# Two-layer pre-norm decoder on eight cores: self attention scores in four row tiles, turned values in the second self attention, loads reordered

## Chip, cores and metric

The kernel runs on the 8 cores of one Trainium2 chip, one batch row on each; nothing is exchanged between cores. The metric is the device time in microseconds of the slowest core, the median of several runs.

## What is computed

Each core has x of 100 tokens by 256 channels and a context of 361 positions by 192 channels. Six residual steps follow each other, each on the layer norm of x:

```
x = x + L0_attn(ln(x))        # 16 heads of 16, softmax(q k^T / 4) v, no output projection
x = x + L0_xattn(ln(x), ctx)  # 16 heads over the 361 context positions, output projection Wo
x = x + L0_ffn(ln(x))         # shared expert + 16 routed experts, top 4 of 16 in 2 of 4 groups
x = x + L1_attn(ln(x))        # 16 heads, causal, biases bq bk bv bo, output projection Wo
x = x + L1_xattn(ln(x), ctx)  # one head of 256 over the context
x = x + L1_ffn(ln(x))         # 8 experts of width 704, top 2
```

Everything is float32 to the reader. The kernel computes the large products in parts: a weight is split into a rounded part and a rest, and three products take the place of one.

## The kernel before

**Engines and order.** Each engine has its own program, and semaphores tie them together. TensorE (PE) multiplies, VectorE (DVE) does the layer norms, the softmax maxima and the residual sums, ScalarE (ACT) does exponentials, evacuations of PSUM and the rounding of weights, GpSimd (POOL) subtracts to get the rests of the weights (`rests`, L361 to L372, the subtraction at L371), and SyncE (SP) starts nearly all DMAs. Every engine works strictly in the order of its program, so the order written out by hand is the schedule. x passes through six layer norms (L652 to L681): statistics on DVE (L657 to L661), the inverse deviation on POOL (`inverse_deviation`, L344 to L346), the normed x on DVE (L671), two transposes on PE (L1009) and their evacuation by ACT (L447) and DVE (L681).

**Loads.** SP starts x, ctx, wkv0, wq0, wo0 and the mask (L283 to L288), then the first chunk of the feed-forward weights (`load_chunk`, L290 to L296), then the copies of the split keys `kS` between the parts of SBUF (L305), chunk 1, small tensors, chunk 2 and the weights of layer 1 (L308 to L319). ACT's queue starts wqkv0, ident, hmask and causal (L433 to L436). Chunks of the second feed-forward start once x has passed the cross attention (L321), the last eight when a product of the same region is done (L331).

**First self attention (s = 0).** While nothing is loaded PE runs 8 products of zeros (`keep_warm(8, 0)`, L1090, product at L1004). After the layer norm (L1009) PE makes four projections (L1037 to L1041, product at L1019), keys and queries of the heads 0 to 7 and 8 to 15. The keys are staged for the scores: `kst` holds for each head all 128 channels with those of the other seven heads masked to zero (DVE at L706 or L708 for the heads 0 to 7; ACT copies the other keys to `k1`, L466, and POOL stages them, L357). A score product then has 128 rows and 400 columns, four heads (L1051). The softmax takes the maximum and subtracts on DVE (L715, L717), the exponential is ACT's (L478), PE turns the probabilities (L1059), ACT evacuates them (L482), and PE multiplies with the values and a column of ones (L1066), so that o comes out by token with the sums. DVE takes the reciprocal of 16 sums a token (L739) and multiplies (L742).

Between these products stand the context keys (`x0_keys`, L1096 to L1105) and `keep_warm` products. ACT evacuates the first context keys at L500 before `evac(2)`, then rounds four pieces of chunk 0 (L504, the rounding at L457) and then evacuates the second half (L507, L500); DVE takes their rest (L692) between the statistics and the normed x of the next layer norm (L758). The cross attention's first score product is at L1148.

**First feed-forward.** POOL's pieces `own[0]` are split around the inverse deviation of the layer norm ahead of it (L408 to L412): two pieces before it, then the rest of them and four of the second feed-forward. Three further pieces (`DVE_STAGE2`, L249) are DVE's and stand between the last `turned_rest` steps (L953 to L960); the rest of the last turned hidden block is L946.

**Second self attention (s = 1).** PE computes the query-key product of layer 1's cross attention (`query_keys(0, 2)`, L1295) and its row product (L1301) before the layer norm. The causal mask is added by one product ahead of each score product (L1050). ACT rounds three pieces (L485) between the query evacuations and the first exponential. `attn_tok` is turned by two PE transposes (L1312), evacuated by ACT (L631), and projected with `wo1` (L1318); DVE adds the result to x (L750).

## Time and profile before

| | us |
|---|---|
| three runs | 156.33, 156.88, 157.0; median 156.88 |
| the profiled execution | 155.69 |
| its span, slowest core (core 6) | 153.9 |
| spans of the cores 0 to 7 | 153.5, 152.1, 153.8, 151.0, 153.3, 152.1, 153.9, 151.0 |

Busy shares on core 6: PE 90%, POOL 69%, ACT 61%, DVE 55%. The profile is of one execution; the rows of the next-but-one section are from core 6 unless another core is named. In a row of the timeline the columns are the start in us from the span's start, the duration in us, the engine, the line of the kernel, the operation, output<-input, the shapes, the count, and in brackets the idle time of the engine ahead of it with what ended it. A merged row covers several instructions.

### The profile page before, as it was taken

How to read it: one execution, taken by the hardware profiler on the slowest of the kernel's cores; microseconds unless marked ns; L12 is line 12 of the kernel's file. 1: busy time of each engine (PE TensorE's matmuls, PEld its weight loads, DVE VectorE, ACT ScalarE, POOL GpSimd, SP SyncE). 2: the span in 40 equal slices, each digit the busy share in tenths (PEclk: the TensorE clock that was granted, in tenths of full speed). 3: DMA queues.
4: the chain of work that ended last, by engine and by line, in shares of the span. 5: the costliest groups of instructions: out<-in, count | busy, mean ns of one | idle time of the engine just before them, and what ended most of it. 6: DMA issues, size and time to landing. Idle time of an engine off the chain costs nothing.

```text
span 153.9 us, 2714 instructions; the slowest of 8 cores (151.0 to 153.9 us)
## 1 busy us (share of the span) xinstructions
PE 138.3 (90%) x934; PEld 110.7 (72%) x938; DVE 85.4 (55%) x231; ACT 94.6 (61%) x204; POOL 106.1 (69%) x100
## 2 busy tenths in 40 slices
PE   6199999999997998989999878999999699989992
PEld 2086685856864676856685544799999599979992
DVE  0425728699864646996751625534434489735231
ACT  2112676599997598967866572453554999754230
POOL 1306126699849999809999572999087699999800
PEclk9956999999999999999999999999999999999999
DMA  4896725999951999989300000004699999800000
GB/s 97 234 269 201 299 77 139 318 260 295 313 179 32 332 328 355 353 299 403 156 4 0 0 0 0 4 0 122 227 357 305 322 312 317 298 0 0 0 4 27
DMA packets 6429, 27.84 MB, mean 181 GB/s; under 512 B 1692, under 2 KB 3024, under 8 KB 4496
## 3 DMA queue, kind: packets, MB, share of 16 engines
q1 hardware_dynamic: 5874, 26.77, 52.4%
q10 hardware_dynamic: 542, 0.90, 2.4%
q8 instruction: 8, 0.13, 0.3%
q14 instruction: 5, 0.04, 0.1%
HBM read 26.82 MB, written 0.10 MB: 175 GB/s over the span
## 4 chain that ended last, share of the span: by engine, by line
PE 59%; DMA 21%; DVE 9%; issue 4%; ACT 3%; POOL 0%; ACTq 0%; SPq 0%; DVEq 0%
DMA w_raw<-ffn_in 17%; PE ps L1227 8%; PE ps L1228 7%; PE ps L1229 7%; DMA ident<-ident_in 4%; PE ps L1051 4%; PE ps L1019 4%; PE ps L1066 3%; PE ps L1165 3%; PE ps L1059 2%; PE ps L1004 2%; PE ps L1185 2%; PE ps L1295 2%; PE ps L1009 2%; PE ps L1257 2%
## 5 line engine op out<-in xcount | busy, mean ns | idle before, releaser
L371 POOL TENSOR_TENSOR w_rest<-w_raw,w_rounded 128x512 fp32r<-128x512 f32 (+2 forms) x55 | 88.5, 1641 | 13.5 <-ACT w_rounded L457 13.3
L457 ACT ACTIVATE w_rounded<-w_raw 128x704 fp32r<-128x704 f32 (+2 forms) x64 | 44.6, 744 | 8.6 <-DMA w_raw<-ffn_in 8.6
L1227 PE MATMUL ps<-w_rounded,xh 128*100 128x352 f32 (+1 forms) x76 | 25.6, 336 | 0.0
L1228 PE MATMUL ps<-w_rest,xh 128*100 128x352 f32 (+1 forms) x76 | 25.4, 334 | 0.0
L1229 PE MATMUL ps<-w_rounded,xl 128*100 128x352 f32 (+1 forms) x76 | 25.3, 333 | 0.0
L1227 PE MATMUL ps<-w_rounded,hiddenTh 128*100 128x256 f32 x56 | 17.0, 303 | 3.1 <-DVE hiddenTl L946 3.1
L936 DVE SCALAR_TENSOR_TENSOR hidden<-sg,comb,ps 100x352 f32<-100x352 f32 x16 | 9.3, 578 | 15.0 <-PE ps L1229 9.8
L1228 PE MATMUL ps<-w_rest,hiddenTh 128*100 128x256 f32 x56 | 15.8, 281 | 0.0
L1229 PE MATMUL ps<-w_rounded,hiddenTl 128*100 128x256 f32 x56 | 15.6, 279 | 0.0
L687 DVE TENSOR_TENSOR w_rest<-w_raw,w_rounded 128x704 fp32r<-128x704 f32 (+1 forms) x11 | 14.3, 1309 | 0.0
L346 POOL TENSOR_TENSOR rstd<-veps,mhalf 100x1 f32<-100x1 f32 x6 | 3.3, 554 | 15.7 <-DVE veps L661 15.7
L946 DVE TENSOR_TENSOR hiddenTl<-ps,hiddenTh 128x300 fp32r<-128x300 f32 (+2 forms) x19 | 8.8, 462 | 9.5 <-ACT hiddenTh L562 9.2
L1229 PEld LDWEIGHTS ps<-w_rounded,xl 128*100 128x100 f32 x76 | 12.5, 164 | 0.8
L1228 PEld LDWEIGHTS ps<-w_rest,xh 128*100 128x100 f32 x76 | 12.5, 165 | 0.7
L1227 PEld LDWEIGHTS ps<-w_rounded,xh 128*100 128x100 f32 x76 | 12.5, 164 | 0.7
L553 ACT ACTIVATE sg<-ps 100x352 f32<-100x352 f32 (+1 forms) x17 | 8.0, 468 | 7.9 <-PE ps L1229 7.9
L1227 PEld LDWEIGHTS ps<-w_rounded,hiddenTh 128*100 128x100 f32 x56 | 9.2, 164 | 4.0 <-DVE hiddenTl L946 3.9
L562 ACT ACTIVATE hiddenTh<-ps 128x300 fp32r<-128x300 f32 (+2 forms) x19 | 7.8, 409 | 5.3 <-PE ps L1257 5.3
L1004 PE MATMUL ps<-idle 128*128 128x512 bf16 x29 | 9.7, 451 | 1.3 <-DVE idle L753 1.2
L527 ACT ACTIVATE pX<-pX,mx 100x361 f32<-100x361 f32 x16 | 9.5, 598 | 0.5 <-DVE mx L784 0.5
L1228 PEld LDWEIGHTS ps<-w_rest,hiddenTh 128*100 128x100 f32 x56 | 9.3, 166 | 0.0
L1229 PEld LDWEIGHTS ps<-w_rounded,hiddenTl 128*100 128x100 f32 x56 | 9.2, 165 | 0.0
(182 smaller groups left out, 260.4 us busy)
## 6 DMA issues: line engine op xcount, KB each, us to landing
w_raw<-ffn_in SPq DMA_DIRECT2D x12, 1088.0 KB, 8.0
w_raw<-ffn_in SPq DMA_DIRECT2D x3, 1536.0 KB, 9.4
w_raw<-ffn_in SPq DMA_DIRECT2D x4, 960.0 KB, 6.9
wqkv<-wqkv_in ACTq DMA_DIRECT2D x1, 768.0 KB, 6.4
wqkv<-wqkv_in SPq DMA_DIRECT2D x1, 768.0 KB
wq<-wq_in SPq DMA_DIRECT2D x1, 512.0 KB
wo<-wo_in SPq DMA_DIRECT2D x1, 512.0 KB
wkv<-wkv_in SPq DMA_DIRECT2D x1, 384.0 KB, 9.3
```

The lines of the kernel that those rows point to most:

```text
L371: pool.tensor_tensor(rest[f][s][:, cols], raw[f][s][:, cols], rounded[f][s][:, cols].bitcast(F32), ALU.subtract).then_inc(weights[f].rest_ ...
L457: act.activation(rounded[f][s][:, cols], raw[f][s][:, cols], ACT.Copy).then_inc(weights[f].rounded, 1)
L527: act.activation(pX[:, h % RING, 0:S], pX[:, h % RING, 0:S], ACT.Exp, scale=-1.0, bias=mx[:, h:h + 1], accum_out=sm[:, h:h + 1]).then_inc( ...
L553: act.activation(gate if f == 0 and c > 0 else sg[c % len(sg)][:, 0:F.W], gate, ACT.Silu).then_inc(q.silu, 1)
L562: act.activation(hiddenTh[c % 2][:, 0:n, :], ps[:, turned_bank(f, c), 0:n * T], ACT.Copy).then_inc(q.hT, 1)
L687: dve.tensor_tensor(rest[1][s][:, cols], raw[1][s][:, cols], rounded[1][s][:, cols].bitcast(F32), ALU.subtract) \
L936: dve.scalar_tensor_tensor(h, sg[c % len(sg)][:, 0:F.W], comb[:, e:e + 1], up, ALU.mult, ALU.mult) \
L946: dve.tensor_tensor(hiddenTl[c % 2][:, 0:n, :], ps[:, turned_bank(f, c), 0:n * T].rearrange("p (b t) -> p b t", b=n), hiddenTh[c % 2][:, 0 ...
L1004: pe.matmul(ps[:, bank, :], idle[:, 0:128], idle[:], start=True, stop=True)
L1227: pe.matmul(out, lh, rh, start=start, stop=False)
L1228: pe.matmul(out, lh, rl, start=False, stop=False)
L1229: return pe.matmul(out, ll, rh, start=False, stop=stop)
```

## The change

- The scores of both self attentions use four row tiles of 32 partitions. Each tile holds two heads; the staged keys are masked only by the parity of the head (`parity`, 2 columns, reduced from hmask by DVE), and DVE stages both halves. POOL's `stage_keys`, ACT's `k1` and the `k_evac` semaphore are gone. The projections go to the banks 4 to 7, the scores to the banks 0 to 3, the heads 8 to 15 in the upper half of the same banks; the fourth projection stands behind the first two score steps.
- In the second self attention the causal mask is written to the four banks ahead of the layer norm. The row product (L1301 of before) and ACT's evacuation of it stand behind the attention's products.
- Its values come out turned: four column tiles of 32 rows (16 of the head, 16 of ones), and four further products with `ones32` that give the sums for each of the 32 rows. DVE takes the reciprocal of 128x200 sums twice and multiplies twice. The output projection takes four products of 128 rows with a `wo1` spread over 32-row groups, loaded in four strided DMAs into a zeroed tile. `attn_tok`, its transposes, ACT's evacuation and the `keep_warm` products there are gone, and so are those in both attentions.
- SP starts ident and hmask behind x, waits for x, and only then starts the others; causal is started behind the mask. `keep_warm(8, 0)` at the start becomes 13.
- `DVE_STAGE2` is gone: POOL takes these three pieces. POOL does one piece ahead of the third inverse deviation instead of two, and six pieces of the second feed-forward ahead of the fourth instead of four.
- Context keys and values use other banks; in the cross attention's end one projection step and one copy change places.

The core of the diff:

```diff
-        kst = at("scratch", "kst", [128, H, T])
+        kst = at("scratch", "kst", [128, KD, 2, T])
+        headsT, sumsT = (at("scratch", n, [128, GROUPS, T]) for n in ("headsT", "sumsT"))
...
-        DVE_STAGE2 = [(2, 0), (2, 1), (2, 2)]
...
             sp.dma_start(x[:], x_in).then_inc(ld.x, 16)
+            sp.dma_start(ident[:], ident_in).then_inc(ld.ident, 16)
+            sp.dma_start(hmask[:], hmask_in).then_inc(ld.hmask, 16)
+            sp.wait_ge(ld.x, 16)
             sp.dma_start(ctx[:, :, 0:S], ctx_in).then_inc(ld.kv0, 16)
...
+            sp.dma_start(causal[:], causal_in).then_inc(ld.const, 16)
...
+            sp.wait_ge(pool_made.wo, 1)
+            for j in range(HG):
+                sp.dma_start(wo1[32 * j:32 * j + HD].rearrange("d (m gg) c -> d m gg c", m=KD),
+                             wo1_in.rearrange("(gg j d) m c -> j d m gg c", gg=2, j=HG)[j]).then_inc(ld.l1, 16)
...
+            pool.memset(ones32[:], 1.0).then_inc(pool_made.ones, 1)
+            pool.memset(wo1[:], 0.0).then_inc(pool_made.wo, 1)
...
-            rests(0, own[0][9:11])
+            rests(0, own[0][9:10])
             inverse_deviation(2)
-            rests(0, own[0][11:])
-            rests(1, own[1][:4])
+            rests(0, own[0][10:])
+            rests(1, own[1][:6])
             inverse_deviation(3)
-            rests(1, own[1][4:6])
-            stage_keys(1)
+            rests(1, own[1][6:8])
...
             x1_query_keys(0)
             turned_x(3)
-            x1_query_keys(1)
             round_weights(1, 2)
             act.wait_ge(scaled.biases, 1)
             self_attention(1)
+            x1_query_keys(1)
             round_weights(1, 1)
-            act.wait_ge(att[1].aT_mm, 1)
-            act.activation(attnT[:], ps[:, 5, 0:KD * T], ACT.Copy).then_inc(att[1].aT_evac, 1)
...
+                def stage_keys(m):
+                    dve.wait_ge(a.qk_mm, 2 * m + 1)
+                    keys = ps[:, PROJECTED[2 * m], 0:T].unsqueeze(1).broadcast_to([128, 2, T])
+                    heads = parity[:].unsqueeze(2).broadcast_to([128, 2, T])
...
+                    for pair in range(2):
+                        groups = slice(2 * pair, 2 * pair + 2)
+                        o, sums = (ps[:, bank, 0:2 * T].rearrange("p (g t) -> p g t", g=2) for bank in ATTENDED[pair])
+                        dve.wait_ge(a.pv_mm, 2 * pair + 2)
+                        dve.reciprocal(sumsT[:, groups, :], sums).then_inc(a.rec, 1)
+                        dve.wait_ge(a.rec, pair + 1)
+                        dve.tensor_tensor(headsT[:, groups, :], o, sumsT[:, groups, :], ALU.mult).then_inc(a.o_done, 1)
...
+                def scores(m, pair):
+                    pe.wait_ge(a.staged, m + 1)
+                    pe.wait_ge(a.q_evac, m + 1)
+                    if m == 1:
+                        pe.wait_ge(a.sub, pair + 1)
+                    for i in (2 * pair, 2 * pair + 1):
+                        rows = slice(32 * i, 32 * i + 32)
+                        pe.matmul(ps[0:T, i, 2 * T * m:2 * T * m + 2 * T], qT[rows, m, :], kst[rows, m].rearrange("p two t -> p (two t)"),
+                                  start=s == 0, stop=True, skip_group_check=True).then_inc(a.s_mm, 1)
...
+                def turned_values(g):
+                    pe.wait_ge(a.pt_evac, g + 1)
+                    pe.wait_ge(a.sub, 3)
+                    o, sums = ATTENDED[g // 2]
+                    cols = slice(T * (g % 2), T * (g % 2) + T)
+                    for j in range(HG):
+                        h = HG * g + j
+                        pe.matmul(ps[32 * j:32 * j + 32, o, cols], V[:, h, :], pT[:, h, :], start=True, stop=True, skip_group_check=True)
+                    for j in range(HG):
+                        h = HG * g + j
+                        last = pe.matmul(ps[32 * j:32 * j + 32, sums, cols], ones32[:], pT[:, h, :], start=True, stop=True,
+                                         skip_group_check=True)
+                    last.then_inc(a.pv_mm, 1)
...
+                for u in range(3):
+                    projection(u)
+                scores(0, 0)
+                scores(0, 1)
+                projection(3)
...
+                    turn(1)
+                    turn(2)
+                    turned_values(0)
+                    turned_values(1)
+                    turn(3)
+                    turned_values(2)
+                    turned_values(3)
...
-            keep_warm(8, 0)
+            keep_warm(13, 0)
...
+            for bank in range(BANKS):
+                pe.matmul(ps[0:T, bank, 0:HG * T], identR[:], causalR[:].rearrange("p h t -> p (h t)"), start=True, stop=True)
...
+            for g in range(GROUPS):
+                pe.wait_ge(a.o_done, g // 2 + 1)
+                last = pe.matmul(ps[0:T, 2, 0:D], headsT[:, g, :], wo1[:, g, :], start=g == 0, stop=g == GROUPS - 1)
```

## Rows read from the trace of the kernel before

**Rows 1.** The profile's 40 slices of the span: granted TensorE clock in tenths
```profile
PEclk9956999999999999999999999999999999999999
```

**Rows 2.** Core 6 by stretch: us, busy us by engine, granted clock, DMA share, GB/s
```profile
8.00:14.00 6.00, 6.00 (x22) 4.61 (x21) 1.57 (x4) 1.01 (x4) 2.04 (x4) 0.50 0.84 249
...
97.60:151.20 53.60, 51.42 (x372) 50.31 (x372) 26.79 (x49) 30.57 (x58) 41.48 (x23) 1.00 0.49 163
```

**Rows 3.** Timeline of core 6, from the first transposes to the first softmax maximum
```profile
7.56 0.60 PE L1009 MATMUL ps<-ident,xn 100*128 100x100 f32 x2 [3.15 <-DMA ident<-ident_in]
...
8.80 3.58 PE L1019 MATMUL ps<-xnT,wqkv 128*128 128x100 f32 x16
...
13.74 0.57 DVE L715 TENSOR_REDUCE mx<-ps 100x4 f32<-100x400 f32 x1 [1.79 <-PE ps L1051]
```

**Rows 4.** Core 7 by stretch, the same six microseconds
```profile
8.00:14.00 6.00, 6.00 (x34) 4.14 (x34) 4.69 (x10) 2.24 (x7) 3.06 (x11) 1.00 1.01 334
```

**Rows 5.** Timeline of core 7: first transposes, projections and first softmax maximum
```profile
6.76 0.39 PE L1009 MATMUL ps<-ident,xn 100*128 100x100 f32 x2 [1.98 <-DMA ident<-ident_in]
...
7.56 2.00 PE L1019 MATMUL ps<-xnT,wqkv 128*128 128x100 f32 x16
...
10.27 0.57 DVE L715 TENSOR_REDUCE mx<-ps 100x4 f32<-100x400 f32 x1 [0.72 <-PE ps L1051]
```

**Rows 6.** Core 6 by stretch, where the first chunk has arrived
```profile
20.00:20.50 0.50, 0.48 (x6) 0.46 (x7) 0.46 (x1) 0.40 (x2) 0.00 (x0) 1.00 0.06 25
```

**Rows 7.** Timeline: rounding of that chunk, rest of the second keys, first cross score
```profile
21.49 2.17 ACT L457 ACTIVATE w_rounded<-w_raw 128x512 fp32r<-128x512 f32 x4
...
25.08 0.52 DVE L692 TENSOR_TENSOR kTl<-ps,kTh 128x362 fp32r<-128x362 f32 x1
...
29.62 0.38 PE L1148 MATMUL ps<-kS,qmh 128*100 128x362 f32 x1 [0.24 <-DVE qml L775]
```

**Rows 8.** Timeline: POOL and DVE from the third to the fourth layer norm
```profile
46.85 2.50 POOL L371 TENSOR_TENSOR w_rest<-w_raw,w_rounded 128x512 fp32r<-128x512 f32 x2
...
49.31 0.56 POOL L346 TENSOR_TENSOR rstd<-veps,mhalf 100x1 f32<-100x1 f32 x1
...
49.84 15.00 POOL L371 TENSOR_TENSOR w_rest<-w_raw,w_rounded 128x512 fp32r<-128x512 f32 x11
...
49.91 0.61 DVE L671 TENSOR_SCALAR xn<-ps,rstd 100x128 f32<-100x128 f32 x2 [1.23 <-POOL rstd L346]
...
69.18 0.55 POOL L346 TENSOR_TENSOR rstd<-veps,mhalf 100x1 f32<-100x1 f32 x1 [4.35 <-DVE veps L661]
...
69.70 3.45 POOL L371 TENSOR_TENSOR w_rest<-w_raw,w_rounded 128x704 fp32r<-128x704 f32 x2
```

**Rows 9.** Timeline: PE waits for the last turned hidden block
```profile
66.13 0.36 PE L1227 MATMUL ps<-w_rounded,hiddenTh 128*100 128x256 f32 x1 [0.98 <-DVE hiddenTl L946]
```

**Rows 10.** Timeline of the second self attention: roundings, first exponential, its end
```profile
73.42 1.98 ACT L457 ACTIVATE w_rounded<-w_raw 128x704 fp32r<-128x704 f32 x3
...
75.30 0.52 ACT L478 ACTIVATE P<-P 100x400 f32<-100x400 f32 x1
...
82.09 0.26 DVE L739 RECIPROCAL rinv<-ps 100x16 f32<-100x16 f32 x1 [3.08 <-PE ps L1066]
...
83.68 1.11 PE L1318 MATMUL ps<-wo,attnT 128*100 128x256 f32 x4
...
84.90 0.42 DVE L750 TENSOR_TENSOR x<-x,ps 100x256 f32<-100x256 f32 x1 [2.09 <-PE ps L1318]
```

**Rows 11.** One line of the kernel, DVE's short reciprocals: ns min/median/max, starts, form
```profile
L789 DVE RECIPROCAL rinv<-sm x4: 165/168/179, 34.9 to 43.4; 100x4 f32<-100x4 f32 x4
```

**Rows 12.** Timeline: column tiles, the row product that moves, a copy of 128x200
```profile
41.06 0.72 PE L1185 MATMUL ps<-pXT,vS 128*32 128x100 f32 x24
...
68.91 1.38 PE L1301 MATMUL ps<-kX,bqkx 128*1 128x361 f32 x4
...
91.79 0.37 DVE L990 COPY p1T<-ps 128x200 f32<-128x200 f32 x1 [0.44 <-PE ps L1337]
```

208 lines of the change are left out of this document (87 added, 121 removed).

## The prediction

> **What bounds the kernel now.** I read the granted clock first, by slices and then by stretches on two cores, next the timeline of core 6 from layer norm to layer norm, and last the single durations. The clock falls only once: on core 6 it stands at its lower level, 1.2 GHz, from 8 to 14 us and at the upper, 2.4 GHz, in all later slices [rows 1, 2]. PE had idled for 3.15 us ahead of that, until ident landed [rows 3]. On core 7 the clock stayed at the upper level [rows 4]. There the first softmax maximum comes 2.71 us after the projections begin (10.27 - 7.56) [rows 5], on core 6 4.94 us after (13.74 - 8.80) [rows 3]. The last stretch, from 97.6 us to the end, has PE busy for 51.4 of 53.6 us [rows 2], and the change touches nothing in it, so a gain made earlier should reach the end. The profiled execution took 155.69 us, 1.79 more than its span, and 1.19 less than the median; I subtract the sum from both.
>
> **The start, up to the cross attention.** PE: ident, started second on SP's queue, lands ahead of the normed x, and thirteen products of zeros fill the wait. The projections then start some 0.3 to 0.6 us sooner, at about 8.3, and run at the upper level. Scores follow after three of the four projections (2.0 us for four [rows 5], so 1.5), staging falls from four heads' to two heads' width, so the first maximum comes at about 8.3 + 2.0 = 10.3 instead of 13.74. What follows it is mostly DVE's softmax work, unchanged, and two `keep_warm` products go: the attention could end 3.5 to 4.5 us sooner.
>
> But that is not what x gains. ACT works in order: behind the attention stand four roundings of chunk 0, and behind them the second half of the context keys, which DVE needs ahead of the normed x. On core 6 ACT reached them at 21.49 [rows 7] without a wait, and the queue had drained only at about 20.2 (DMA share 0.06 from 20.0 on [rows 6]). Reached 4 us sooner, they wait. The bytes are the same, and SP now waits for x ahead of ctx, which I take to cost 0.3 us (bounds: nothing, where wqkv0 covers it; 3 us, the time by which ctx starts later). So the chunk is there at 20.5; plus 2.17 of rounding [rows 7], 0.5 of evacuation and the unchanged 29.62 - 25.08 = 4.54 us from the keys' rest to the first cross score [rows 7], that gives 27.7 instead of 29.62: **-1.9 us** on core 6. Its bounds are 0 and -4.6. The row tiles of this stage lie beside this wait, so that whether they overlap costs nothing here. POOL's three larger memsets come while it waits for x. Inside the cross attention one projection step changes places on a PE that has no gap there: nothing.
>
> **Third to fourth layer norm.** POOL is late for the inverse deviation: DVE waits 1.23 us for it [rows 8]. One piece fewer ahead of it, 2.50 / 2 = 1.25 us [rows 8], takes 1.15 us off this wait, so it starts at 48.16 on the old clock. After it, POOL has 8 pieces of the first kind and 6 of the second instead of 7 and 4. Before, eleven took 15.00 us; the added ones are 1.25 and, by the two that stood behind the next inverse deviation, 3.45 [rows 8]. POOL is then free at 48.16 + 0.55 + 15.00 + 1.25 + 3.45 = 68.4. Taking the DVE pieces away lets the last turned block follow at once and takes off PE's 0.98 us [rows 9]; with the earlier start the variance is ready at 67.2 to 68.2. So the stall goes and POOL is late next: the inverse deviation starts at 68.4 instead of 69.18 [rows 8], **-0.8 us**. Bounds: -0.3, if POOL's pieces are slower, and -2.0, if POOL were in time. Query product and mask products lie beside this on PE.
>
> **Second self attention, counted on the old clock from 69.18.** The mask products and the row product go from the front, and the first maximum comes some 0.7 us sooner. Yet the fourth projection now stands behind two score steps, so ACT evacuates its queries about 1.1 us later, and the three roundings (1.98 us [rows 10]) stand between that and the first exponential: 76.4 instead of 75.30 [rows 10]. Behind it ACT's eight operations of 0.5 us follow without a gap, PE's `keep_warm` products no longer stand between them, and the last values end at 81.35, some 0.7 ahead of the old 82.05 (DVE's reciprocal starts at 82.09 [rows 10]). The old tail is 84.90 - 82.09 = 2.8 us [rows 10]. The new one has two reciprocals of 128x200. No row has one. Four elements take 0.168 us [rows 11], sixteen 0.26 [rows 10]: 7.4 ns for each further element, so 0.26 + 184 x 0.0074 = 1.62 us. The other bound is a plain copy of that size, 0.37 us [rows 12]. I take 1.62, as the only rows of this operation give it. The first pair runs beside the last values, 79.95 to 81.6, its product to 82.0; the second to 83.6 and 84.0; then two of the four projection steps, 0.55 each by 1.11 / 2 [rows 10], give 85.1. PE's row product, 1.38 us [rows 12], lies beside. Sum: **+0.2 us**. With the cheap reciprocal PE would be last (81.35 + 1.3 + 4 x 0.5, 84.6): -0.3; upper bound +1.2, if the tiles do not overlap and the steps behind them are late too.
>
> The Trainium skill (VectorE: DVE Perf Modes, First, the fixed hardware budget) says that a reciprocal is an iterative divide with a repeat count of 8. Read as eight cycles for each element at the engine's 0.96 GHz, an estimate by that page is 1.67 us for 200 elements, and the sum would be +0.3. It speaks against the change here, and our rows show the slope only up to sixteen elements.
>
> As to tiles, 24 records of 100 columns in column tiles took 0.72 us, 0.03 us each [rows 12], where 16 untiled records took 2.00 us, 0.125 each [rows 5]; for row tiles no row exists. I take them as overlapping in pairs. The Trainium skill (TensorEngine Tiling (Array Packing), Key Properties) has it that a change of tiling mode drains TensorE; the kernel now does that around each score step. By that rule each change would cost something more, towards the upper bound of +1.2 for the second attention; the sum itself stays.
>
> The strided loads of `wo1` and three more issues on SP end some 10 us ahead of their use; the fourth to sixth layer norms keep their order.
>
> **Sum.** -1.9 - 0.8 + 0.2 = -2.5: the span 153.9 becomes 151.4, the profiled 155.69 would be 153.2, and the median 156.88 becomes **154.4**. A measurement of this kernel can tell about 0.5%, 0.8 us, from no change.
>
> **The rivals.**
> - *The chunk does not hold the start.* If removing ctx from x's side lets the queue drain earlier, or the slower cores share memory more evenly, the start gives -4.3 instead of -1.9: 152.0. For it: on core 7 the loads went at 334 GB/s in the stretch where core 6 had 249 [rows 2, 4]. Against: the bytes are the same. Chance 0.2.
> - *The transfers take the start.* SP's wait leaves the queue empty and the chunk comes 2 us later, or a reciprocal and tile switches cost the upper bounds: the start gives nothing, or the attention +1.2 and the start -1. Either way 156.1. For it: ctx, wkv0, wq0 and the mask all start about 3 us later, and the PE waits for them in turn. Chance 0.2.
> - *The clock falls in the second attention: slower.* All `keep_warm` products there are gone, and PE waits for the late first exponential (about 1.7 us), where it was busy before. If that drops the clock to 1.2 GHz, PE's work takes up to 4.94 / 2.71 = 1.8 times as long [rows 3, 5]. Of the 15.7 us from 69.18 to 84.90 I take 4.8, a third, as work of PE on the path at that level: 0.8 x 4.8 = 3.8 us, 158.2. The sign turns beyond 2.5 / 0.8 = 3.1 us of such work. Against: on core 7 PE also idled for 1.98 us at the start [rows 5], and the clock held [rows 4]; PE's gaps here are shorter than the 3.15 us after which it fell [rows 3]. Chance 0.1.
> - *The change does not do what it says.* The row tiles run one after the other: each score step takes twice as long. In the first attention the chunk hides it, in the second it adds 0.5: 154.9. Chance 0.05.
>
> The forecast itself has 0.45, with a range of its own of 153.3 to 155.5.
>
> **How the numbers follow.** Faster by over 0.5% (below 156.1): the forecast, the first rival, the last, and a third of the second, 0.45 + 0.2 + 0.05 + 0.06 = 0.76. Within 0.5%: the rest of the second, 0.14. Slower: the clock's case, 0.10. The range leaves out that case and what lies beyond the first: 151.6 to 157.0.
>
> **What would show it.** Clock: 1.0 on every core from 8 to 14 us, the first maximum at about 10.3 on core 6. ACT's first rounding of chunk 0 (L457) waits for a DMA for 2 to 3 us on the slower cores, and the first cross score stands at about 27.7. The fourth inverse deviation has no idle time ahead of it on POOL, and DVE waits for it. In the second attention the first exponential comes some 7.2 us after the inverse deviation, the two reciprocals take 1.6 us each, x is added 15.9 us after it. Wrong would be: no wait at the roundings (then below 153), a clock of 0.5 between 70 and 95 us (then above 156), reciprocals of 0.4 us, or an idle PE in the last feed-forward that takes the gain back.

## The result, and the profile after

The changed kernel takes 159.99 us (median of 4 executions, 159.06 to 162.3), beside 156.94 for the kernel before on the same chip: a ratio of 1.0203, 95% interval 1.0108 to 1.0298. It is slower by 1 to 3%, where 154.4 and a range up to 157.0 were predicted. The intervals here and below leave out executions in which the cores of one die ran longer at a lower clock, or that took over 1.5% more than the fastest of the same kernel; medians hold them all, so the two need not agree. The profiled execution took 159.21 us, with a span of 157.4.

The first view is the list of the cores (span and mean granted clock). Before, the mean clocks lay between 0.967 and 1.000:

```profile
core 0: 156.9 us, clock 0.924
core 1: 150.6 us, clock 0.985
...
core 4: 157.4 us, clock 0.924
...
core 6: 157.3 us, clock 0.924
```

The second is the granted clock of the slowest core, 4, in 40 slices. Where [rows 1] has one fall, ahead of the first attention, this has two others, at 16 to 31 us and at 71 to 86 us:

```profile
PEclk9999776599999999997555999999999999999999
```

The start of that core, from its timeline (start, duration, engine, line, operation; in brackets the idle time ahead of it and what ended it). It answers to [rows 3] and [rows 7]:

```profile
1.19 4.54 PE L1003 MATMUL ps<-idle 128*128 128x512 bf16 x13 [1.19 <-DVE idle L751]
...
6.31 0.47 PE L1008 MATMUL ps<-ident,xn 100*128 100x100 f32 x2 [0.59 <-DVE xn L662]
...
8.73 0.72 PE L1049 MATMUL ps<-kst,qT 32*100 32x200 f32 x8
...
9.36 0.57 DVE L706 TENSOR_REDUCE mx<-ps 100x4 f32<-100x400 f32 x1 [0.21 <-PE ps L1049]
...
19.02 0.43 DVE L648 BATCH_NORM_STATS2 stats<-x 100x6 f32<-100x256 f32 x1
...
21.35 2.19 ACT L456 ACTIVATE w_rounded<-w_raw 128x512 fp32r<-128x512 f32 x4 [4.51 <-DMA w_raw<-ffn_in]
...
23.28 0.56 POOL L357 TENSOR_TENSOR rstd<-veps,mhalf 100x1 f32<-100x1 f32 x1
...
23.92 0.53 DVE L683 TENSOR_TENSOR kTl<-ps,kTh 128x362 fp32r<-128x362 f32 x1 [3.53 <-ACT kTh L493]
...
26.15 3.58 PE L1018 MATMUL ps<-xnT,wq 128*128 128x100 f32 x16
...
30.06 0.86 PE L1170 MATMUL ps<-kS,qmh 128*100 128x362 f32 x1
```

The attention is done 5.2 us sooner than on this core before (layer norm at 19.02, then 24.22). All of it is lost by the first cross score, 30.06 us as before (30.04). ACT stands 4.51 us at its roundings until chunk 0 lands; behind them in its queue is the second half of the keys, behind POOL's rest of the same chunk is the inverse deviation. Then the query products run at half clock, 3.58 us for sixteen. The same stretch by two microseconds (us, PE busy with records, granted clock, DMA share, GB/s):

```profile
18.00:20.00 2.00, 2.00 (x5) 0.51 0.75 203
20.00:22.00 2.00, 2.00 (x7) 0.64 0.87 244
...
26.00:28.00 2.00, 2.00 (x10) 0.50 0.62 150
```

At 18 us the clock falls while PE is busy without a pause. On the eight cores the first cross score comes at 28.0 to 32.5 us (before: 25.9 to 30.0).

The second loss stands around the fourth layer norm; it answers to [rows 8] and [rows 10]:

```profile
49.84 0.56 POOL L357 TENSOR_TENSOR rstd<-veps,mhalf 100x1 f32<-100x1 f32 x1 [0.57 <-DVE veps L652]
50.37 19.69 POOL L375 TENSOR_TENSOR w_rest<-w_raw,w_rounded 128x512 fp32r<-128x512 f32 x14
70.02 0.55 POOL L357 TENSOR_TENSOR rstd<-veps,mhalf 100x1 f32<-100x1 f32 x1
...
66.95 1.38 PE L1322 MATMUL ps<-kX,wqxT 128*128 128x361 f32 x4
71.01 0.56 PE L1008 MATMUL ps<-ident,xn 100*128 100x100 f32 x2 [2.69 <-DVE xn L662]
...
74.15 1.00 PE L1049 MATMUL ps<-kst,qT 32*100 32x200 f32 x8
...
83.88 1.41 DVE L743 RECIPROCAL sumsT<-ps 128x200 f32<-128x200 f32 x1 [1.81 <-PE ps L1070]
...
89.50 0.42 DVE L748 TENSOR_TENSOR x<-x,ps 100x256 f32<-100x256 f32 x1 [1.47 <-PE ps L1338]
```

The variance is ready at 67.7, the inverse deviation comes at 70.02, as POOL has its pieces in front of it. PE has nothing to do for 2.69 us, then starts the attention, and the clock falls:

```profile
70.00:72.00 2.00, 0.93 (x4) 1.00 1.00 322
...
73.00:75.00 2.00, 2.00 (x14) 0.50 0.99 344
...
83.00:85.00 2.00, 2.00 (x36) 0.50 0.00 0
```

From the inverse deviation to the next layer norm core 4 takes 19.93 us; the three cores whose clock held take 16.0. One of them, core 1, had the same pause of 2.69 us and one of 1.36 behind it, so that a pause of this length does not always bring the clock down:

```profile
68.25 0.56 PE L1008 MATMUL ps<-ident,xn 100*128 100x100 f32 x2 [2.69 <-DVE xn L662]
...
74.97 0.55 PE L1057 MATMUL ps<-ident,P 100*100 100x100 f32 x4 [1.36 <-ACT P L471]
```

All that lies behind is unchanged: 9.02 us to the sixth layer norm, and 58.1 to 59.6 us from there to the end (before: 57.8 to 59.7).

### The profile page after: what moved, and what is told of

It reads as the page before. It is cut to its first block, busy times and chain, and to the rows that moved or that the text cites. A ratio compares the mean times of both kernels' runs of the same rounds, so it can differ in the third digit from the quotient of the medians.

```text
span 157.4 us, 2813 instructions; the slowest of 8 cores (150.6 to 157.4 us)
## 1 busy us (share of the span) xinstructions
PE 143.7 (91%) x981; PEld 114.7 (73%) x983; DVE 85.4 (54%) x231; ACT 93.6 (59%) x201; POOL 109.3 (69%) x101
## 4 chain that ended last, share of the span: by engine, by line
PE 52%; DMA 16%; POOL 14%; ACT 7%; DVE 5%; issue 3%; SPq 2%; DVEq 0%; ACTq 0%
DMA w_raw<-ffn_in 13%; POOL w_rest L375 12%; PE ps L1250 9%; PE ps L1252 8%; PE ps L1251 8%; PE ps L1018 4%; ACT w_rounded L456 2%; ACT pX L520 2%; DMA x<-x_in 2%; PE ps L1057 2%; PE ps L1280 2%; PE ps L1215 1%; PE ps L1187 1%; PE ps L1207 1%; PE ps L1008 1%
## 5 line engine op out<-in xcount | busy, mean ns | idle before, releaser
L375 POOL TENSOR_TENSOR w_rest<-w_raw,w_rounded 128x704 fp32r<-128x704 f32 (+2 forms) x58 | 93.6, 1646 | 12.3 <-ACT w_rounded L456 12.2
L456 ACT ACTIVATE w_rounded<-w_raw 128x704 fp32r<-128x704 f32 (+2 forms) x64 | 44.4, 742 | 10.5 <-DMA w_raw<-ffn_in 10.3
L949 DVE TENSOR_TENSOR hiddenTl<-ps,hiddenTh 128x300 fp32r<-128x300 f32 (+2 forms) x19 | 8.8, 463 | 10.3 <-ACT hiddenTh L555 9.9
L678 DVE TENSOR_TENSOR w_rest<-w_raw,w_rounded 128x704 fp32r<-128x704 f32 x8 | 10.6, 1326 | 0.0
L1003 PE MATMUL ps<-idle 128*128 128x512 bf16 x26 | 8.0, 451 | 1.3 <-DVE idle L751 1.2
```

What stands on the lines that cost most here:

```text
L375: pool.tensor_tensor(rest[f][s][:, cols], raw[f][s][:, cols], rounded[f][s][:, cols].bitcast(F32), ALU.subtract).then_inc(weights[f].rest_ ...
L456: act.activation(rounded[f][s][:, cols], raw[f][s][:, cols], ACT.Copy).then_inc(weights[f].rounded, 1)
L678: dve.tensor_tensor(rest[1][s][:, cols], raw[1][s][:, cols], rounded[1][s][:, cols].bitcast(F32), ALU.subtract) \
L949: dve.tensor_tensor(hiddenTl[c % 2][:, 0:n, :], ps[:, turned_bank(f, c), 0:n * T].rearrange("p (b t) -> p b t", b=n), hiddenTh[c % 2][:, 0 ...
L1003: pe.matmul(ps[:, bank, :], idle[:, 0:128], idle[:], start=True, stop=True)
```

## The experiments

Four marks and stretches of every run, in us, smallest to largest over the eight cores of its one profiled execution, worked out from the starts of DVE's first statistics, POOL's inverse deviations and the first cross score (A: first cross score; B: from it to the third layer norm; C: from that to the fourth inverse deviation; D: from that to the fifth layer norm, and on how many cores it took over 17). "(held)" leaves out the four cores whose clock stayed at half through the whole first attention (core 1 of g3_all, cores 3 and 5 of k1_best, core 5 of k2_old_roundings), see below.

```
run                 ratio to before (95%)   A          B          C          D            over 17
before                                      25.9-30.0  17.7-18.3  21.8-22.5  16.2-17.4    3
after               1.020 (1.011 to 1.030)  28.0-32.5  18.2-18.9  21.1       16.0-20.7    5
f1_fill_gap         1.014 (1.006 to 1.022)  27.4-31.4  18.1-18.9  21.1       16.0-18.7    2
f2_pool_split       1.011 (1.003 to 1.019)  28.1-32.2  18.2-18.8  18.9-20.2  16.0-19.0    6
f3_no_x_wait        median 161.9            26.4-30.9  18.2-18.8  21.1       16.0-20.7    6
f4_keys_first       1.022 (1.014 to 1.029)  25.8-29.7  21.1-22.3  21.1       16.0-20.7    5
g1_two_fills        1.007 (1.003 to 1.011)  26.5-31.4  18.2-18.9  21.1       16.0-16.1    0
g2_keys_early       1.028 (1.018 to 1.038)  24.9-32.2  21.1-25.6  21.1       16.0-20.7    7
g3_all              0.987 (0.978 to 0.996)  25.3-26.9  21.3-26.5  18.9-20.0  16.0-16.2    0 (held)
h1_before_late_pool one run, 161.2          27.8-30.1  17.7-18.3  26.3-26.6  16.2-17.4    3
k1_best             0.980 (0.971 to 0.988)  25.6-27.9  19.2-19.8  18.9-20.1  16.0         0 (held)
k2_old_roundings    1.001 (0.996 to 1.006)  28.2-31.3  18.3-18.9  18.9-19.8  16.0-16.2    0 (held)
k3_bare_first       1.000 (0.996 to 1.004)  25.0-28.6  21.3-22.7  18.9-19.8  16.0-16.2    0
m1_second_fill      one run, 158.1          27.5-31.3  18.2-18.8  21.1       16.0-18.7    5
n1_long_start       0.978 (0.974 to 0.982)  26.6-27.1  19.2-19.8  19.0-19.8  16.0         0
n2_no_split         0.985 (0.977 to 0.992)  26.3-27.3  19.2-22.6  21.1-21.7  16.0-16.4    0
```

**The pause ahead of the fourth layer norm.** Eleven idle products of 0.21 us:

```diff
             query_keys(0, 4)
+            keep_warm(11, 7)
             layer_norm(3)
```

> After, with eleven idle products put into the 2.7 us in which TensorE waits ahead of the fourth layer norm's transposes. Theory (the pause lets the clock fall): the granted clock stays at 1.00 through the second attention on every core, and from the third inverse deviation to the next layer norm it takes 16.0 us on all eight cores where after took 19.9 to 20.7 on four and 17.9 on one; the time is 1 to 4 us under after's, the less the more the start's late cores set the end. Rival (the idle products that the change took out inside the attention held the clock, or reciprocals and the late first exponential cost the time): four or five cores stay at 18 to 20.7 us with slices of clock at 0.5, and the time is within 0.5 us of after's.

The stretch D fell to 16.0 or 16.1 on six cores and was 18.7 on two, which is neither the theory (all eight) nor the rival (four or five). On those two the clock falls later than in the changed kernel, at 77.5 us or behind, where that fell at 69 to 73. What stands in front of it (core 1, timeline and stretches):

```profile
77.06 0.55 PE L1057 MATMUL ps<-ident,P 100*100 100x100 f32 x4 [1.36 <-ACT P L471]
```

```profile
76.00:78.00 2.00, 0.94 (x8) 1.00 0.00 0
78.00:80.00 2.00, 2.00 (x26) 0.61 0.00 0
80.00:82.00 2.00, 2.00 (x40) 0.50 0.00 0
```

A second pause: PE waits for ACT's late first exponential, then the clock falls. The six cores that held had the same 1.36 us.

**Making POOL punctual.** Two pieces moved behind the inverse deviation:

```diff
-            rests(1, own[1][:6])
+            rests(1, own[1][:4])
             inverse_deviation(3)
-            rests(1, own[1][6:8])
+            rests(1, own[1][4:8])
```

> After, with GpSimd doing four pieces of the second feed-forward's weights ahead of the fourth layer norm's inverse deviation, not six. Theory (GpSimd is late there by its pieces, and its lateness makes the pause of TensorE): second layer norm to that inverse deviation goes from 21.1 us to 18.8 to 19.7, the 2.7 us pause shrinks to about 1, the clock holds and the attention takes 16.0 us; 3 to 5 us under after. Rival 1 (the third layer norm's start is what is late): that stretch stays over 20.5. Rival 2 (the clock falls anyway, for the attention's own gaps): the stretch shrinks but the attention stays at 18 to 20.7 us on several cores, and the time falls by 1.5 to 2.5 us only.

The lateness went nearly as expected (C 18.9 to 20.2, for 18.8 to 19.7), no pause over 0.5 us is left ahead of the transposes, and the clock did not hold: D stayed over 17 on six cores. That is rival 2's pattern. The pause of 1.36 us for the exponential stood before the fall on these six, and on the two that held.

**Both pauses filled, and the second alone.**

```diff
                 scores(1, 0)
+                if s == 1:
+                    keep_warm(6, 5)
                 turn(0)
```

> After, with the eleven idle products ahead of the fourth layer norm's transposes and six more where TensorE waits some 2 us for the second attention's first exponential. Theory (either pause, or both, lets the clock fall): on all eight cores the granted clock holds at 1.00 through the second attention and it takes 16.0 to 16.2 us; the time stays over before's for what the start costs, 1.5 to 4 us under after. Rival (the narrow products themselves, 32 rows or 17 to 32 columns wide, with no pause, let it fall): one core or more still takes 18 us or longer.

All eight cores at 16.0 to 16.1, and no slice of the clock under 0.9 behind 36 us on any but the last one of core 7 (0.86). The ratio goes from 1.020 to 1.007, about 2 us, so this is some two thirds of what the change had lost. The narrow products of the second attention do not let the clock fall once both pauses are filled.

> After, with the six idle products ahead of the second attention's first transposes alone, and the 2.7 us pause ahead of the fourth layer norm's transposes as it is. Theory (the two pauses add up, each is half of it: with the first filled two of eight cores fell, with both filled none): two to four cores take 18 us or more in the second attention. Rival 1 (the second pause decides alone): all eight take 16.0 to 16.2. Rival 2 (the first alone decides): five or more at 18 to 21, as in after.

Five cores over 17. They took 17.1 to 18.7, less than the 17.9 to 20.7 of the changed kernel's five, so this is no clean win for rival 2. Which pause counts for more stays open: with the second alone left, two of eight cores fell in one run (the fill) and six in another (POOL punctual); with the first alone left, five. What holds is the sum over all runs. In the seven profiled executions with idle products in both places (g1, g3, k1, k2, k3, n1 and n2 of the table) none of 56 cores took over 17; in the five without any (after, f2, f3, f4 and g2), 29 of 40 did.

**A pause in front of the old attention.** The kernel before with POOL's later pieces moved ahead, to make a pause there:

```diff
-            rests(1, own[1][:4])
+            rests(1, own[1][:6])
             inverse_deviation(3)
-            rests(1, own[1][4:6])
```

> The kernel before, with GpSimd doing two more pieces of weights ahead of the fourth layer norm's inverse deviation: a pause of TensorE of some 2.4 us ahead of that layer norm's transposes, in front of the old attention with its idle products. Theory (the pause itself lets the clock fall): from that inverse deviation to the next layer norm 18 to 21 us instead of 16.2 on several cores, with slices at 0.5 of the clock. Rival (the old attention, full-height products and idle products, holds the clock whatever stands ahead of it): 15.2 to 16.4 us on all eight cores, clock 0.95 or more there, and a time 0 to 2.5 us over before.

The clock fell on all eight cores (on core 4 to 0.50 from 67 to 74 us), and yet the attention took 16.2 to 17.4, as before. The run does not decide between the two: the fall came elsewhere, around a pause of 4.1 to 5.2 us ahead of the last turned hidden block, and the last products of the feed-forward, the query product and the row product stood between it and the attention. The clock was back between 1.6 us ahead of the fourth inverse deviation and 1.0 us behind it, so that the attention saw next to nothing of the lower one. The time, 161.2, comes from a wait that I had not foreseen. POOL's pieces, DVE's first rest and PE's pause on core 4:

```profile
58.66 9.70 POOL L371 TENSOR_TENSOR w_rest<-w_raw,w_rounded 128x704 fp32r<-128x704 f32 x6
...
62.98 6.13 DVE L686 TENSOR_TENSOR w_rest<-w_raw,w_rounded 128x704 fp32r<-128x704 f32 x1
...
69.65 0.53 PE L1226 MATMUL ps<-w_rounded,hiddenTh 128*100 128x256 f32 x1 [4.88 <-DVE hiddenTl L945]
```

A subtraction that takes 0.88 us elsewhere took 6.13: it was started during the third of POOL's six pieces, and ended 0.75 us after the last of them, at 68.36, had. It did not share; it waited for the four pieces that were still to run or to end. The Trainium skill (SBUF — State Buffer, SBUF: two separate sides) names a cause: of a VectorE operation with two inputs in SBUF and a GpSimd operation that reads SBUF, the one that starts first holds an exclusive lock for its whole instruction. By that rule, the trace agrees in that DVE is blocked; that it also waits for the pieces behind the one that ran is what the trace adds. What POOL's lateness alone costs the old kernel stays open; the change, which takes the three rests from DVE, had no such wait in this stretch.

**The loads' order.** SP's `wait_ge(ld.x, 16)` taken out.

> After, without SyncE's wait for the input x ahead of the context's loads: these are issued some 2 us sooner. Theory (the first chunk of weights, landing from 21.3 to 24.5 us, sets the first cross attention's start through ScalarE's queue, and it lands as the sum of the bytes ahead of it): first maximum later by 0 to 1 us as x, the identity and the first weights share the engines, chunk landing sooner by 0 to 1.5 us, first cross score within 1 us of after's 28.0 to 32.5; time within 1.5 us of after. Rival (the wait is what makes the chunk late): the chunk lands 2 us sooner or more on every core, first cross score 26 to 28, time 2 us or more under after.

The first cross score came at 26.4 to 30.9, 1.6 us sooner at both ends and so more than the 1 us of the theory, and ACT's roundings started between 0.3 us later and 3.2 us sooner than on the same core of the changed kernel, not 2 us sooner on every core as by the rival. The median of four was 161.9, the profiled execution 158.5. The wait costs the start some 1.5 us, and the time does not tell it: inconclusive.

**Taking the chunk off the path.** ACT's four roundings go behind the queries' copies, and five of them into its loop over the heads; POOL's first three pieces behind the inverse deviation:

```diff
             self_attention(0, lambda: rounded_keys(0))
-            round_weights(0, 4)
             rounded_keys(1)
...
                     x0_exp(h + 2)
+                if h < 5:
+                    round_weights(0, 1)
...
-            rests(0, own[0][:1])
             inverse_deviation(1)
-            rests(0, own[0][1:3])
```

> After, with ScalarE's four roundings of the first chunk behind its copies of keys, values and queries, and GpSimd's first three pieces behind the inverse deviation and two groups of masked queries: no wait for the chunk stands ahead of the first cross score. Theory: inverse deviation 0.9 us behind the layer norm's start of 19.0 to 20.7 on every core, first cross score at 24.9 to 26.6 instead of 28.0 to 32.5, cross attention 17.7 to 18.3 us; 3 to 5 us under after, and less where GpSimd's later pieces stretch the feed-forward (second layer norm to third inverse deviation over 21.1). Rival 1 (the queries' weights or the mask are late as well, or the clock falls anyway): first cross score stays at 28 or later on most cores. Rival 2 (the first feed-forward waits for its weights whatever is gained ahead of it): the score is sooner, and the stretch behind the second layer norm longer by the same, time within 1 us of after's.

The inverse deviation now stood 0.93 us behind the layer norm's start on every core, and the first cross score at 25.8 to 27.8 on five. But B took 2.4 to 3.4 us more on each core, and gave it back, so that the ratio, 1.022, is that of the changed kernel. One explanation was that ACT is what the cross attention waits for, and that each rounding in its loop is paid. The next run tests it.

> After, with ScalarE's six roundings of the first chunk behind its copies of keys, values and queries but ahead of the first exponential, and GpSimd's first three pieces as in the run before. Theory (in the run before, ScalarE paid the five roundings inside the cross attention, which it bounds): first cross score at 24.9 to 27 us on cores whose clock holds, and the cross attention at 17.7 to 19 us instead of 21.3 to 22.2; 3 to 5 us under after's cores at the second layer norm. Rival (GpSimd's pieces between the third and fourth group of masked queries stretch it): the cross attention stays at 21 us or more.

All six roundings between the queries' copies and the first exponential: B again at 21.1 to 21.9, and 25.6 on core 3, whose clock fell in it. The theory fell, and the number is the rival's: the stretch is the same with five of the roundings in the loop or all six ahead of it. On core 0 of the run with all, below, ACT rounds where it should start the exponentials:

```profile
25.36 3.22 ACT L456 ACTIVATE w_rounded<-w_raw 128x512 fp32r<-128x512 f32 x6
...
28.48 0.59 ACT L516 ACTIVATE pX<-pX,mx 100x361 f32<-100x361 f32 x1
```

**All together.** Both fills (two products are enough at the first, where POOL's split has closed most of the pause), POOL's split, the keys early, and one idle product each behind the first attention's last two groups, as the kernel before had them:

```diff
-            self_attention(0, [lambda: x0_keys(0, 0), lambda: x0_keys(0, 1), lambda: None, lambda: None])
+            self_attention(0, [lambda: x0_keys(0, 0), lambda: x0_keys(0, 1), lambda: keep_warm(1, 1), lambda: keep_warm(1, 3)])
```

> After, with all: the chunk's roundings behind the queries' copies, GpSimd's two pieces moved behind the fourth layer norm, two idle products ahead of that layer norm's transposes and six ahead of the second attention's first transposes, and one idle product behind each of the first attention's last two groups. Theory (after loses by its pauses and its clock, and by the chunk ahead of the cross attention, not by the new attention): layer norm at 19.2 to 21, first cross score 25 to 27, cross attention 17.7 to 19, 18.9 us to the third inverse deviation, 16.0 for the second attention, then 64.7 as before: end at 142 to 146 and a time of 146.5 to 151 us, 4 to 7% under before. Rival (the first attention's clock falls all the same, or the chunks bind the feed-forward): 151 to 157 us.

Faster than before by 0.4 to 2.2%; the three executions compared took 153.7 to 155.3, over the expected 146.5 to 151 and within the rival's 151 to 157: the cross attention took 21.3, not 19 at most, and the stretch to the sixth layer norm 9.8 to 10.0 instead of 9.02. The median of all seven, 156.4 beside 156.8, shows next to nothing of the gain. Then it was taken apart.

> The run with all, without the two idle products of the first attention. Theory (two products of 0.4 us are little beside the pauses; the clock fell at the start for the pauses): start as in the run with all, time within 0.7 us, clock 0.98 or more over the kernel on six cores or more. Rival (the narrow products of the first attention let the clock fall unless something wide stands between them, as the run with the keys early, without them, had slices at 0.5 on five of eight cores): three cores or more with slices of 0.5 to 0.7 between 15 and 30 us, first cross score 28 us or later there, time 1.5 to 4 us over the run with all.

Mostly the rival's result. Four of eight cores are at 0.5 between 18 and 24 us, none of the seven held cores with the two products; on two of the four the first cross score is at 28 or later, on the others at 27.1 and 27.3. The ratio is 1.000 beside 0.987. By the two intervals the difference is 1.3% give or take 1%, the medians of all executions differ by 0.3 us alone, so that the clock's fall is shown and its price is rough. On core 7, PE and its stretches:

```profile
16.43 1.75 PE L1074 MATMUL ps<-V,pT 100*100 100x17 f32 x16
18.02 2.76 PE L1123 MATMUL ps<-ctx,wkv 96*128 96x362 f32 x4
```

```profile
16.00:18.00 2.00, 2.00 (x23) 0.95 0.56 199
18.00:20.00 2.00, 2.00 (x6) 0.50 0.62 164
```

No pause: PE's record is full. In after the same happened on five cores (0, 1, 2, 4, 6), between 17.8 and 19.7 us; the other three fell at 23 to 24.5, in the wait for the chunk.

> The run with all, but with the chunk's roundings and GpSimd's first pieces where after has them, ahead of the copies of keys, values and queries. Theory (the chunk's landing sets the start once more, TensorE pauses for it and the clock falls): first cross score at 27 to 31.5 on most cores, cross attention 18.2 to 18.9; the second layer norm within 1 us of the run with all on cores whose chunk lands by 22 us, up to 3 us later on those where it lands at 24; second attention 16.0 to 16.2 on all. Time 0 to 3 us over the run with all. Rival (the roundings' place is worth nothing, as what they gain ahead of the first score the cross attention gives back): within 0.7 us of it.

1.001 beside 0.987: by these the chunk's place is worth 1.4% give or take 1%, some 2 us, within the 0 to 3 expected; the medians, 156.9 and 156.4, differ by less. With it as after has it, the first cross score is at 28.2 or later on every core.

**Spreading the roundings.** POOL rounds the chunk's first two pieces itself, ACT puts one each behind the first two query copies and two behind the middle values:

```diff
-        BY_POOL = [(1, 0), (1, 1)]
+        BY_POOL = [(0, 0), (0, 1), (1, 0), (1, 1)]
...
+                if g < 2:
+                    round_weights(0, 1)
             context_values(1)
-            round_weights(0, 6)
+            round_weights(0, 2)
```

> The run with all, but with GpSimd rounding the chunk's first two pieces itself, ScalarE's other four put one each behind the copies of the first two groups of queries and two behind the middle values. Theory (in the run with all, ScalarE's six roundings of 3.2 us ahead of the first exponential made the cross attention 21.3 us): the first exponential starts some 1.5 us sooner, the cross attention takes 18.5 to 20 us, and the time is 1.3 to 2.8 us under the run with all. Rival (GpSimd's longer list between the masked queries, or its rests, holds the cross attention): 21 us or more there, time within 0.7 us of that run.

The first exponential came at 27.04 on core 0 instead of 28.48, B fell to 19.2 to 19.8, and the executions compared took 152.0 to 154.3. So it was ACT's roundings, and not GpSimd's list, which grew here, that had stretched B. But two of seven executions still took over 160 us, and the profile caught two such cores, 3 and 5. Core 3:

```profile
8.57 0.60 PE L1006 MATMUL ps<-ident,xn 100*128 100x100 f32 x2 [2.80 <-DVE xn L660]
```

```profile
6.00:8.00 2.00, 0.00 (x0) 0.97 0.14 43
8.00:10.00 2.00, 1.43 (x6) 0.50 0.28 10
...
24.00:26.00 2.00, 2.00 (x14) 0.50 0.03 8
```

Its second layer norm starts at 30.73 us, that of core 5 at 29.81, those of the others at 19.6 to 21.9. Here x was late, and the clock stayed at half from 8 to 35 us, through the whole attention, with PE busy all the time from 8.57 us on. Before, core 6 left the lower level at 14 us [rows 2]. The row-tiled attention is not enough to explain this: ten other cores of the runs with it fell at 8 to 9 us and were back between 11 and 16 us, core 6 of this run among them. Four stayed down to 34 or 35 us, and what sets these apart no run shows.

> The run with the roundings spread, with nineteen idle products at the kernel's start instead of thirteen (they then reach to 6.5 to 7.2 us; the transposes of the first layer norm waited until 6.9 to 8.6). Theory (single cores on which the input lands late let the clock fall in the pause ahead of the first layer norm, and the narrow first attention then runs at half clock up to 30 us, 9 us later at its end): no core has its second layer norm's start over 23 us, none has slices at 0.5 from 8 to 30 us; executions at 160 us and over are gone, the median is 151.5 to 153.5 us, and a core that was early loses up to 0.5 us. Rival (such cores are disturbed from outside, whatever TensorE did before): one or more executions of 10 still at 160 us or over, median within 0.5 us of 154.6.

The only edit is `keep_warm(19, 0)` for 13. All six executions now took 152.77 to 153.17 us, every core at 0.989 or more, and no slice of the profile is under 0.9 but the last one of core 4 (0.88): the ratio is 0.978 (0.974 to 0.982), faster than both kernels. Over the executions compared that is no different from the 0.980 of the run ahead of it; what is new is that none lies outside, and the median of all goes from 154.6 to 152.9. Core 0, its idle products and its transposes:

```profile
1.19 7.04 PE L1001 MATMUL ps<-idle 128*128 128x512 bf16 x19 [1.19 <-DVE idle L749]
...
8.07 0.34 PE L1006 MATMUL ps<-ident,xn 100*128 100x100 f32 x2
```

The products also delay the transposes there (6.91 with thirteen), so a core that was early loses 0.7 to 1.3 us, more than the 0.5 expected; but the slowest core counts. Six executions are few beside two of seven, and x was ready for the layer norm by 6.05 us on every core of this profile, where cores 3 and 5 above had it at 6.40 to 6.56. The next run, with the same nineteen products, had it at 6.25 and 6.33 on two cores, and their clock held.

> The run with nineteen idle products at the start, but with GpSimd's six pieces ahead of the third inverse deviation, as after has them, and eleven idle products over the pause that they make. Theory (GpSimd's two pieces cost what they take, wherever the clock holds): second layer norm to third inverse deviation 21.1 us instead of 18.9 to 20.1, second attention 16.0 on all cores, end and time 1 to 2.2 us over the run with nineteen. Rival (the later stage waits for those pieces otherwise, so they are given back): last stages shorter by the same, time within 0.5 us.

C went back to 21.1 to 21.7 with the clock held, 1.4 to 2.2 us more per core; the executions compared, 153.05 to 155.3, are 0.3 to 2.3 over. Over half of it comes back later: as means over the cores, C is 1.73 us longer and D 0.10, but it is 9.02 instead of 9.94 us from the fifth to the sixth layer norm, and 0.24 less behind that: 0.7 us net. The theory holds for that stretch and the rival for most of the time. (On core 2 the clock fell once in the cross attention, 22.6 us.) Two of its six executions took 165 us, with cores 0 and 1 at a mean clock of 0.82; the kernel before had one of 166.7, with cores 4 and 5 at 0.83 and 0.82. So nineteen idle products do not end every long execution; what they were put in against is single cores at 0.92, and in twelve executions none is left.

## Why the prediction was wrong, by its own steps

Two steps failed. The second attention was summed at full clock with its idle products gone (+0.2 us; the clock fell on five of eight cores, and it took 0.6 to 4.5 us more than before on these). And the start was given -1.9 us from the chunk's arrival on one core (it gave -1.0 to +6.6 by core). On core 6, for which the sum was made, the terms came out so: the first cross score -0.82 (for -1.9), the cross attention +0.60 (for nothing), the third layer norm to the fourth inverse deviation -0.76 (for -0.8), the second attention +4.52 (for +0.2), the rest -0.11; together +3.4, the 153.9 that became 157.3.

**The first attention: right, while the clock held.** First maximum at 9.55 on core 6 (forecast 10.3), 9.4 to 11.0 over the cores; the attention's end on core 6 came 4.5 us sooner (layer norm at 19.29, before 23.80). Eight records of row tiles took 0.72 us, 0.09 each where an untiled projection takes 0.125 at half the columns [rows 5]: they overlap. Their edges cost a little. At the full clock one untiled record starts 0.11 us behind the last one of the projection ahead of it, even where the product is another; from the last projection to the first score of the row tiles, and from the last score to the next projection, it is 0.26 us, alike on nearly every core. The drain that the prediction weighs for a change of tiling mode would look like this; at 0.1 to 0.15 us an edge it decides nothing here.

**The chunk: mechanism right, size wrong.** "So the chunk is there at 20.5" nearly held on core 6, for which it was worked out (20.83), and not on most of the others: ACT's roundings start at 19.5 to 24.6 us, each behind a wait of 2.1 to 6.7. I had the number from one core, whose queue had drained at 20.2 [rows 6], and the slowest core sets the time. The -1.9 us of the first cross score became -1.0 to +6.6 by core (28.80 on core 6, for 27.7). Two things behind the arrival were missing from the sum: POOL's rest of the same chunk stands ahead of the inverse deviation, which came 1.9 to 6.5 us behind the layer norm's start (before: 0.92), and the query products ran at half clock on most cores, 3.58 us on core 4 for what takes 2.0 at the full one.

**The clock at the start: missed.** The part took two `keep_warm` products out of the first attention and priced them as time saved. With one product put back in each of two places, the fall at 18 to 20 us was on none of seven cores; without them on four of eight, and the ratio was 1.3% higher, give or take 1%.

**The cross attention: a term put at nothing.** "Inside the cross attention one projection step changes places on a PE that has no gap there: nothing" was wrong by 0.5 us on every core. Before, the last two batches of values stood together; after, the projection step stands between them, and the last values, which DVE and the residual sum wait for, come later. Core 6 before, then after:

```profile
44.18 1.52 PE L1185 MATMUL ps<-pXT,vS 128*32 128x100 f32 x48
...
45.82 0.26 DVE L808 TENSOR_TENSOR oT<-ps,rinvT 128x100 f32<-128x100 f32 x1 [0.53 <-PE ps L1185]
```

```profile
43.50 0.72 PE L1207 MATMUL ps<-pXT,vS 128*32 128x100 f32 x24
44.15 0.68 PE L1215 MATMUL ps<-wo,oT 128*100 128x256 f32 x2
44.76 0.72 PE L1207 MATMUL ps<-pXT,vS 128*32 128x100 f32 x24
...
45.62 0.26 DVE L809 TENSOR_TENSOR oT<-ps,rinvT 128x100 f32<-128x100 f32 x1 [0.99 <-PE ps L1207]
```

Between DVE's last two products with the turned reciprocals it is 0.79 us before and 1.26 after, alike on all eight cores. No run puts the step back; by these rows it would return 0.47 us, also in the fastest run.

**Third to fourth layer norm: sum right, cover wrong.** The forecast had the fourth inverse deviation 20.2 us behind the third, and 0.8 us sooner behind the third layer norm; it came 20.18 behind (70.02 - 49.84 on core 4, the same on core 6) and 0.76 sooner (21.11 for 21.87). That it stood at 68.20 on core 6, near the 68.4 of the forecast, is chance: the 68.4 was counted on the times of the kernel before, without the -1.9 of the start. That "the stall goes and POOL is late next" is what happened. But I let the products of PE lie beside it and did not ask what PE does once they are done: the variance was ready 1.3 to 2.3 us ahead of POOL, and the row product of 1.38 us had been moved behind the attention. That is the pause of 1.65 to 2.69 us.

**Second attention: right where the clock held.** There x is added 15.56 us after the inverse deviation, where 15.9 was forecast and 15.72 was measured before: -0.15 us in place of +0.2. The first exponential comes 7.14 us after it (forecast 7.2), the reciprocals take 1.41 us each (forecast 1.62). The slope from four and sixteen elements was 15% too steep, and the estimate by the Trainium skill (VectorE: DVE Perf Modes, First, the fixed hardware budget), 1.67, was further off; the measurement decides.

**The rival that decided had a chance of 0.1.** It gave 3.8 us; where the clock fell for the whole attention, D was 3.9 to 4.7 us longer than on the cores that held. Against it I held that PE had also idled for 1.98 us on core 7 at the start and the clock had held, and I had said that the clock falls only once. That was read on core 6. Core 7 of the kernel before, some 50 us later, shows the opposite:

```profile
62.37 0.36 PE L1227 MATMUL ps<-w_rounded,hiddenTh 128*100 128x256 f32 x1 [1.79 <-DVE hiddenTl L946]
```

```profile
64.00:66.00 2.00, 2.00 (x5) 0.50 0.99 339
```

Cores 0, 5 and 7 have this fall behind a pause of 1.8 us; core 6, with the 0.98 us of [rows 9], does not. The pause alone does not decide it: core 3 had 1.80 us in the same place, cores 1 and 2 had 1.67 and 1.61, and their clock held. The clock's row of all eight cores would have shown it and put this rival well over 0.1, as the change made pauses of 1.4 to 2.7 us in two places and took the fillers out of the attention between and behind them.

## What to carry to other kernels

Idle products (`keep_warm`) are part of the schedule: before removing them, or moving a product away from a place where TensorE waits, look at the granted clock on every core and at each pause of TensorE that the change makes, with its length, and fill it. What an engine in order waits for (here a chunk of weights that nothing needed yet) must stand behind what the next stage needs, and the work itself must go where the engine is idle, not into the next stage. A step that changes places on an engine without gaps still delays what stood behind it. A faster first stage is worth nothing until the arrival that follows it is known on the slowest core.

## What the runs showed of the hardware

- The clock fell with no pause of TensorE in the record (at 17.8 to 20 us, during or behind products of 17 columns). On four cores where it fell at 8 to 10 us it stayed at half up to 34 or 35 us, TensorE busy throughout; on ten others with the same attention it was back between 11 and 16 us.
- Which cores fall is not settled by the length of the pause: of the eight cores of one profile, 2.69 us brought the clock down on one and not on another, and with 1.36 us as the only pause two fell in one run and six in another. It also differs between executions of one kernel: core 1 of the changed kernel has mean clocks from 0.904 to 0.985.
- Two one-product fillers of 0.4 us kept the clock up at 18 to 24 us on seven of seven cores, where it fell on four of eight without them.
- DVE waited out four GpSimd operations in a row for one subtraction, 6.13 us for 0.88.
- A change between untiled records and four row tiles takes 0.26 us from start to start at the full clock, where untiled records follow each other at 0.11. A reciprocal of 128x200 from PSUM took 1.41 us.
